# ln(dt) in the exponents' sums instead of a product of the rows with dt, in a Mamba-2 block with a feed-forward layer

### What does this kernel compute?

```python
dt = softplus(dt + dt_bias)
X = (hs * dt[..., None]).reshape(b, nchunk, CH, H, P)
A_cs = cumsum(A * dt, axis=-1)                   # within a chunk
Lmat = exp(segsum(A * dt))                       # exp(A_cs[l] - A_cs[s]), l >= s
Gm = einsum('bclhn,bcshn->bclsh', Cc, Bc)
Y_diag = einsum('bclsh,bcshp->bclhp', Gm * Lmat, X)
states = einsum('bclhn,bclhp->bchpn', B_decay, X)
...
y = Y_diag + Y_off + D * hs
# gate, norm by group, out projection, layernorm, residual, then a gated feed-forward layer
```

### Which lines change?

The product `xdt` is gone from the chunk loop, and the diagonal product reads the plain rows `hst`. The prologue takes the largest dt of each head, sums these over the heads as a bound, divides dt by it, takes ln, splits it into three bf16 parts and stores them. Each unit loads them as 12 more rows of the exponents' stationary matrix, so that the sums hold ln(dt/bound) too, and the Exp adds ln(bound) back as its bias. The state's product keeps dt in `to_end`.

```diff
-KS = KR + 12
+KN = KR + 3 * UP
+KS = KN + 3 * UP
...
+                sp.wait_ge(s_lnd, 3)
+                sp.wait_ge(s_lrest, 2)
+                for p3 in range(3):
+                    sp.dma_start(lnd_dram[p3].rearrange("J r q i l -> (J r q i) l"), lnd_part[p3][:, :])\
+                      .then_inc(s_lst, 16)
                 group(G - 2, 1, True)
...
                 pool.tensor_tensor(dt_s[:, :], zr[:, :], d[:, :], ALU.add).then_inc(s_dt, 1)
-                pool.wait_ge(s_tab, 2)
+                pool.wait_ge(s_lnd, 2)
+                pool.tensor_tensor(lnd_rest[:, :], lnd[:, :], lnd_part[0][:, :], ALU.subtract).then_inc(s_lrest, 1)
+                pool.wait_ge(s_lnd, 3)
+                pool.tensor_tensor(lnd_part[2][:, :], lnd_rest[:, :], lnd_part[1][:, :], ALU.subtract)\
+                    .then_inc(s_lrest, 1)
+                pool.wait_ge(s_tab, 1)
...
                 def decays():
+                    act.wait_ge(s_scaled, 1)
+                    act.activation(a["ln_bound"][:, :], bound[:, :], ACT.Ln).then_inc(s_lnb, 1)
+                    act.activation(lnd[:, :], scaled[:, :], ACT.Ln).then_inc(s_lnd, 1)
                     act.wait_ge(s_cum, 1)
...
+                    act.wait_ge(s_lnd, 1)
+                    act.activation(lnd_part[0][:, :], lnd[:, :], ACT.Copy).then_inc(s_lnd, 1)
                     act.wait_ge(s_cum, 3)
                     act.activation(part[0][:, :], banks(2, 2), ACT.Copy).then_inc(s_parta, 1)
...
                 group(2, True, True, True)
+                act.wait_ge(s_lrest, 1)
+                act.activation(lnd_part[1][:, :], lnd_rest[:, :], ACT.Copy).then_inc(s_lnd, 1)
...
                 def a_dt():
+                    dve.wait_ge(s_dt, 1)
+                    dve.reduce_max(most[:, :], dt_s[:, :], axis=mybir.AxisListType.X).then_inc(s_most, 1)
                     dve.wait_ge(s_dtv, 1)
...
+                    dve.wait_ge(s_bound, 1)
+                    dve.tensor_copy(bound[:, :], banks(0)[:, 0:1]).then_inc(s_inv, 1)
+                    dve.wait_ge(s_inv, 1)
+                    dve.reciprocal(inv_bound[:, :], bound[:, :]).then_inc(s_inv, 1)
+                    dve.wait_ge(s_inv, 2)
+                    dve.tensor_scalar(scaled[:, :], dt_s[:, :], inv_bound[:, :], DT_MIN, ALU.mult, ALU.max)\
+                       .then_inc(s_scaled, 1)
...
                 def tables():
-                    dve.tensor_copy(dts[:, 0, :, :, :].rearrange("p J c h -> p c J h"),
-                                    dt_t[:, :, :].rearrange("p c (J h) -> p c J h", J=G)).then_inc(s_tab, 1)
...
                 def cumulate():
+                    pe.wait_ge(s_most, 1)
+                    pe.wait_ge(s_dtv, 1)
+                    pe.wait_ge(s_par, 16 * 5)
+                    pe.matmul(banks(0)[:, 0:1], ones[:, :], most[:, :], start=True, stop=True).then_inc(s_bound, 1)
                     pe.wait_ge(s_adt, 1)
...
+                    pe.wait_ge(s_inv, 1)
                     for n in range(2):
...
+                    for p3 in range(3):
+                        lo = KN + UP * p3
+                        sp.dma_start(sums_st[lo:lo + UP, :, :], lnd_dram[p3, J, :, q, :, :].rearrange("r i l -> i r l"))\
                           .then_inc(s_sums, 16)
                     load_bcg(J, q, 0)
...
                     act.activation(m_t[c % 2][:, :, :], D.rearrange("p (r n) -> p r n", r=2), ACT.Exp,
-                                   scale=-1.0).then_inc(s_dexp, 1)
+                                   bias=a["ln_bound"][:, :], scale=-1.0).then_inc(s_dexp, 1)
...
-                def scale_dt(J, q, c):
-                    if c == 0:
-                        dve.wait_ge(s_tev, tile4(J, q, UP))
-                        dve.wait_ge(s_dts, 16 * J + 16)
-                    wait(dve, s_yd, done8(J, q, max(c - 1, 0)))
-                    dve.tensor_tensor(pairs(xdt[c % 2][:, :]), pairs(hst[:, c, :]), by_head(0, c, q),
-                                      ALU.mult).then_inc(s_xdt, 1)
...
-                    scale_dt(J, q, 0)
                     decay_products(J, q, 0)
...
-                        if c + 1 < NC:
-                            scale_dt(J, q, c + 1)
...
-                            pe.wait_ge(s_sums, 16 * 7 * (2 * J + q + 1))
+                            pe.wait_ge(s_sums, 16 * 10 * (2 * J + q + 1))
...
                         pe.wait_ge(s_m, done8(J, q, c) + 1)
-                        pe.wait_ge(s_xdt, done8(J, q, c) + 1)
...
-                                last = pe.matmul(YD[r * HD:(r + 1) * HD, tok(i)], xdt[s][:, x0:x0 + HD],
+                                last = pe.matmul(YD[r * HD:(r + 1) * HD, tok(i)], hst[:, c, x0:x0 + HD],
                                                  m_t[s][:, r, tok(i)], start=True, stop=True)
```

More of the change, by code:

```diff
@@ L40 @@
 EPS = 1e-5
+DT_MIN = 1e-37
 DFF = 1376
@@ L80, in build @@
         acs_dram = nc.dram_tensor("acs_scratch", (G, G, 3, 2, L), BF16, kind="Internal").ap()
-        dts_dram = nc.dram_tensor("dts_scratch", (G, P, 3, NC, 16), F32, kind="Internal").ap()
+        lnd_dram = nc.dram_tensor("lnd_scratch", (3, G, 2, 2, UP, L), BF16, kind="Internal").ap()
+        dts_dram = nc.dram_tensor("dts_scratch", (G, P, 2, NC, 16), F32, kind="Internal").ap()
         psum = ctx.enter_context(nc.psum_tensor("psum", [P, 8 * BANK], F32))
@@ L113, in build @@
         cpar = sb("cpar", [P, 2 * UP, TAPS + 2], F32)
+        ln_bound = sb("ln_bound", [P, 1], F32)
         def sem(name):
@@ L290, in prologue @@
     xT_hi, xT_lo, acc, ident, tri, ones = (a[n] for n in ("xT_hi", "xT_lo", "acc", "ident", "tri", "ones"))
-    dts_dram, w_main = a["dts_dram"], a["w_main"]
+    dts_dram, lnd_dram, w_main = a["dts_dram"], a["lnd_dram"], a["w_main"]
     w_hi, w_lo, w_raw, hb, mv, rstd, eps_t, x_sb, stats = (
@@ L316, in prologue @@
         to_end = sb("pto_end", [P, NC, HEADS], F32)
-        dts = sb("pdts", [P, 3, G, NC, 16], F32)
+        dts = sb("pdts", [P, 2, G, NC, 16], F32)
         adt = sb("padt", [P, NC, HEADS], F32)
@@ L320, in prologue @@
         rest = sb("prest", [HEADS, L], F32)
+        most = sb("pmost", [HEADS, 1], F32)
+        bound = sb("pbound", [P, 1], F32)
+        inv_bound = sb("pinv_bound", [P, 1], F32)
+        scaled = sb("pscaled", [HEADS, L], F32)
+        lnd = sb("plnd", [HEADS, L], F32)
+        lnd_part = [sb(f"plnd{n}", [HEADS, L], BF16) for n in range(3)]
+        lnd_rest = sb("plnd_rest", [HEADS, L], F32)
         cpar = [sb(f"pcpar{k}", [P, TAPS + 1], F32) for k in range(2)]
@@ L335, in prologue @@
         s_tab, s_tabst = sem("tab"), sem("tabst")
+        s_most, s_bound, s_inv, s_lnb = sem("most"), sem("bound"), sem("inv"), sem("lnb")
+        s_scaled, s_lnd, s_lrest, s_lst = sem("scaled"), sem("lnd"), sem("lrest"), sem("lst")
         s_part, s_parta, s_keep = sem("part"), sem("parta"), sem("keep")
@@ L412, in _ @@
                 sp.wait_ge(s_part, 16 * 48)
+                sp.wait_ge(s_lst, 16 * 3)
+                sp.wait_ge(s_lnb, 1)
                 sp.wait_ge(s_tabst, 16)
@@ L507, in decays @@
                 def decays():
+                    act.wait_ge(s_scaled, 1)
+                    act.activation(a["ln_bound"][:, :], bound[:, :], ACT.Ln).then_inc(s_lnb, 1)
+                    act.activation(lnd[:, :], scaled[:, :], ACT.Ln).then_inc(s_lnd, 1)
                     act.wait_ge(s_cum, 1)
-                    act.activation(dts[:, 2, :, :, :].rearrange("p J c h -> p c J h"),
+                    act.activation(dts[:, 1, :, :, :].rearrange("p J c h -> p c J h"),
                                    banks(2, 2).rearrange("p (c J h) -> p c J h", c=NC, J=G), ACT.Exp)\
@@ L648, in tables @@
                     dve.wait_ge(s_dec, 2)
-                    dve.tensor_tensor(dts[:, 1, :, :, :].rearrange("p J c h -> p c J h"),
+                    dve.tensor_tensor(dts[:, 0, :, :, :].rearrange("p J c h -> p c J h"),
                                       dt_t[:, :, :].rearrange("p c (J h) -> p c J h", J=G),
@@ L823, in heads @@
     w_main, banks = a["w_main"], a["banks"]
-    bcg_dram, acs_dram, dts_dram = a["bcg_dram"], a["acs_dram"], a["dts_dram"]
+    bcg_dram, acs_dram, lnd_dram, dts_dram = a["bcg_dram"], a["acs_dram"], a["lnd_dram"], a["dts_dram"]
     sums_mv, sums_st, half_st, cpar = (a[n] for n in ("sums_mv", "sums_st", "half_st", "cpar"))
@@ L840, in heads @@
         bcg = [sb(f"bcg{s}", [P, UP, 3, P], F32) for s in range(2)]
-        dts = sb("dts", [P, 3, NC, 16], F32)
+        dts = sb("dts", [P, 2, NC, 16], F32)
         m_t = [sb(f"m_t{s}", [P, 2, UC], F32) for s in range(2)]
         edec = [sb(f"edec{s}", [P, UC], F32) for s in range(2)]
-        xdt = [sb(f"xdt{s}", [P, UC], F32) for s in range(2)]
         xdec = [sb(f"xdec{s}", [P, UC], F32) for s in range(2)]
@@ L862, in heads @@
         s_d, s_dabs, s_dexp, s_e, s_eexp, s_m = (sem(n) for n in ("d", "dabs", "dexp", "e", "eexp", "m"))
-        s_xdt, s_xdec, s_carry, s_state = sem("xdt"), sem("xdec"), sem("carry"), sem("state")
```

(14 more changed lines are left out.)

### What did one profiled run look like?

One profiled execution on the slowest core, in us unless ns is written; L12 is line 12 of the kernel. 1 busy time (PEld: TensorE's weight loads), 2 busy tenths in 40 slices (PEclk: granted clock), 3 DMA queues, 4 the chain that ended last, 5 costly groups with the idle time before them and its releaser, 6 DMA issues. The chain is left out here.

```text
span 2050.8 us, 30966 instructions
## 1 busy us (share of the span) xinstructions
PE 1936.5 (94%) x10944; PEld 1539.9 (75%) x10944; DVE 1514.5 (74%) x1771; ACT 1128.3 (55%) x1456; POOL 530.4 (26%) x372
## 2 busy tenths in 40 slices
PE   6899999999999999999999999999999999978997
PEld 5687777777777777777777777777777777756886
DVE  7767787678768976797678858885879587974236
ACT  4445566556655665566457646664676467632133
POOL 1332260225012601351135113510341034200001
PEclk9999999999999999999999999999999999989999
DMA  3464323342224232332333333333323332411122
GB/s 99 128 170 139 131 88 94 95 144 88 91 91 135 94 98 95 117 107 93 100 109 105 107 100 109 105 101 101 113 87 115 105 113 84 150 56 42 50 63 93
DMA packets 101735, 210.59 MB, mean 103 GB/s; under 512 B 14512, under 2 KB 40752, under 8 KB 101616
## 3 DMA queue, kind: packets, MB, share of 16 engines
q1 hardware_dynamic: 99104, 204.32, 31.2%
q0 software_dynamic: 2512, 4.46, 0.7%
HBM read 191.70 MB, written 17.04 MB: 102 GB/s over the span
## 5 line engine op out<-in xcount | busy, mean ns | idle before, releaser
L58 PE MATMUL psum<-xT_hi,w_hi 128*128 128x512 f32 x1336 | 541.8, 406 | 23.6 <-DVE w_lo L988 9.2
L59 PE MATMUL psum<-xT_lo,w_hi 128*128 128x512 f32 x1336 | 522.8, 391 | 0.0
L60 PE MATMUL psum<-xT_hi,w_lo 128*128 128x512 f32 x1336 | 522.1, 391 | 0.0
L1304 POOL TENSOR_TENSOR hsc<-hb,cpar 128x1024 f32<-128x1024 f32 x64 | 137.3, 2145 | 891.6 <-ACT hb L1081 891.6
L1184 DVE SCALAR_TENSOR_TENSOR hb<-psum,cpar,hb 128x1023 f32<-128x1023 f32 x189 | 242.2, 1282 | 140.2 <-ACT hb L1062 135.6
L58 PEld LDWEIGHTS psum<-xT_hi,w_hi 128*128 128x128 f32 x1336 | 251.1, 188 | 105.2 <-issue 36.6
L60 PEld LDWEIGHTS psum<-xT_hi,w_lo 128*128 128x128 f32 x1336 | 251.1, 188 | 54.9
L59 PEld LDWEIGHTS psum<-xT_lo,w_hi 128*128 128x128 f32 x1336 | 251.5, 188 | 46.7
L1155 DVE TENSOR_TENSOR m_t<-m_t,bcg 128x1024 f32<-128x1024 f32 x128 | 206.9, 1617 | 15.2 <-ACT m_t L1016 14.4
L1011 ACT ACTIVATE psum<-psum 128x1024 f32<-128x1024 f32 x128 | 129.5, 1012 | 160.7 <-PE psum L1351 160.7
L66 PE MATMUL psum<-w_hi,g_hi 128*128 128x512 f32 x512 | 205.5, 401 | 3.8 <-DVE g_lo L1239 3.2
(11 more groups left out here) (143 smaller groups left out, 3141.1 us busy)
## 6 DMA issues: line engine op xcount, KB each, us to landing
bcg<-bcg_scratch SPq DMA_DIRECT2D x128, 768.0 KB, 4.4
w_raw<-w_main SPq DMA_DIRECT2D x256, 256.0 KB, 2.6
w_raw<-w_ffn SPq DMA_DIRECT2D x22, 256.0 KB, 2.6
w_raw<-w_down SPq DMA_DIRECT2D x22, 256.0 KB, 2.6
w_raw<-w_bcdt SPq DMA_DIRECT2D x17, 256.0 KB, 2.9
bcg_scratch<-hb SPq DMA_DIRECT2D x8, 512.0 KB, 3.2
bcg_scratch<-pb_st SPq DMA_DIRECT2D x8, 512.0 KB, 3.4
bcg_scratch<-pg_st SPq DMA_DIRECT2D x8, 512.0 KB, 4.6
```

The lines of the kernel that those rows point to most:

```text
L58: pe.matmul(out, w_hi[:, w], x_hi[:, kc, cols], start=(kc == 0), stop=False)
L59: pe.matmul(out, w_hi[:, w], x_lo[:, kc, cols], start=False, stop=False)
L60: last = pe.matmul(out, w_lo[:, w], x_hi[:, kc, cols], start=False, stop=(kc == KC - 1))
L1304: pool.tensor_tensor(hsc[:, 4 * q + i, :], hb[i % 2][:, :], cpar[:, 4 * q + i, TAPS + 1:TAPS + 2].to_broadcast([P, L]), ALU.mult).then_inc ...
```

### What were the times without the change?

| what | before |
|---|---|
| median of three runs (lowest to highest) | 2051.25 us (2049.37 to 2051.92) |
| time of the profiled execution | 2052.61 us |
| its span in the profile | 2050.8 us |
| busy: TensorE matmul (PE) | 1936.5 us, 94% |
| busy: its weight load (PEld) | 1539.9 us, 75% |
| busy: VectorE (DVE) | 1514.5 us, 74% |
| busy: ScalarE (ACT) | 1128.3 us, 55% |
| busy: GpSimd (POOL) | 530.4 us, 26% |

### What was expected?

The prediction took TensorE to bound the kernel where the change acts. From 2051.3 us it took off 13 us of TensorE's waits and added 3 us for the prologue, giving 2041 us, range 2031 to 2051.

### Did it help?

New time over old: 0.9838, so faster.

The kernel after takes 2017.27 us (2016.94 to 2020.21) against 2050.31 us for the kernel before, timed beside it: a ratio of 0.9838, with a 95% interval of 0.9827 to 0.9850. That is 33 us faster; 10 were forecast. The profiled execution's span is 2015.6 us, 35.2 us less than before.

What follows compares the result with a forecast made beforehand.

Steps and rivals of the forecast that it cites:

- TensorE is the bound: Where the change acts, TensorE is busy 1936.5 of 2050.8 us; VectorE's saving counts only where TensorE waits for it.
- the terms for `state` and `m_t`: In the chunk loop, TensorE's waits for state would shrink by about 6 us and those for m_t by 2.
- the meter: TensorE's own waits within the change's reach: 13.4 us for state, 7.1 us for m_t, 6.0 us for xdec.
- The head of a unit: At a unit's start, GpSimd's xdec no longer runs beside xdt; about 5 of TensorE's 6.0 us of waits go.
- The prologue was sized too low: Before the passes, ScalarE's Ln, table load and extra copy, and VectorE's steps before Ln, would add 3 us.
- the deeper sums and the three more loads: In each unit, three more small row sets loaded and a deeper contraction would cost TensorE nothing visible.
- The way to a slower kernel: Chunk chain held by ScalarE's Abs and Exp, so m_t waits lengthen; prologue costs 5 us: 2056 us; chance of slower 0.10.

### Why the direction was right and the size a third of it

The measured outcome is 33 us faster, and its main cause is a collision in the second unit of each pass. There GpSimd adds up squares over 1024 columns while VectorE makes `xdt`, the rows times dt, for the next chunk. Both of that product's operands lie in SBUF, and it took 2.88 us beside the add, against a median of 0.684. VectorE's queue fell behind for three chunks, its product for `m_t` ran into GpSimd's second add (3.19 us, against 1.66 in the kernel after), and TensorE waited for `state` and `m_t`. With only 24 of the 128 products put back into the kernel after, as dead work in just these chunks, it took 2049.79 us (ratio to the kernel before 0.9989, against 0.9838 without them). With the adds cut to one column and every product kept, the kernel before fell to 2018.54 us.

Point by point:

- **That TensorE is the bound, and VectorE's saving counts only where TensorE waits, was right.** The 64 products of first units, put back as dead work, cost about 4.5 us, though they are half of them, and nearly all of that stood at the units' heads.
- **The step that failed is the size of the terms for `state` and `m_t`, taken as 6 + 2 us.** In their place the trace shows 34.8 us: second units got shorter by 4.35 us in each of 8 passes. The forecast took one median product, 0.68 us, ahead of each of 8 waits. But the group's mean was 1008 ns and its longest 2884, so 129.0 - 128 x 0.684 = 41 us of the group were excess over the median. The three products of a second unit, 2.88 + 1.54 + 1.54 us, hold 3.9 us of excess (the two later ones beside GpSimd's xdec, with VectorE's queue already late), or 31 us in 8 passes, in exactly the chunks where TensorE waited. The median hid them. That 31 is close to the 34.8 is in part chance, as the second collision, that of `m_t`, adds 1.5 us a pass, and some of VectorE's delay is hidden: eight products of first units took 1.54 us too, and those units lost nothing.
- **The second half of that error is the meter.** The forecast took TensorE's matmul waits, 13.4 us for state and 7.1 us for m_t, as the most that could be had. They all went, but second units and units' heads together gained 40.7 us. Idle time between matmuls fell by only 25.6 us (2050.8 - 1936.5 before, 2015.6 - 1926.9 after) where the span fell by 35.2 us; the other 9.6 us came out of busy time, with the same work, and 8.8 of them out of the products with the state (126.3 to 121.2 us) and with xdec (123.6 to 119.9 us). So part of the waiting was booked as busy time. The weight loads showed more of it: their idle time ahead of the product with the state went from 32.2 to 12.0 us, ahead of the diagonal product from 57.1 to 49.4 us, and ahead of the product with xdec from 12.7 to 4.8 us, 35.8 us in all, where the idle time between these same matmuls went from 28.2 us to none. The Trainium skill, "Trainium Kernel Development and Optimization", Performance Expectations, warns that matmul busy time is a bad measure of the distance to roofline, since matmuls are pipelined, and names MFU (the matmuls' work as a share of the peak) and the busy share of the weight loads as the good ones. This trace agrees on the busy times: with the same work, that of the matmuls fell by 9.6 us and that of the weight loads by 3.7 us. That the idle time ahead of weight loads meters waits better is a reading of this case alone.
- **The head of a unit was right.** About 5 us were expected from xdec without xdt beside it; the heads gave 5.9 us, and TensorE's 6.0 us of waits for xdec went to none. With all products put back as dead work, the way from a first unit to the second was 39.39 us again, against 38.93 without them.
- **The prologue was sized too low, 3 us against 4.8.** The detour over Ln cost 1.14 us at TensorE, less than the 3. What made it more came from places that the forecast hadn't named: TensorE's longer wait for w_lo (the low part of the weights), which VectorE makes beside GpSimd's new subtraction, 1.3 us, and a fall of the clock, 1.6 us (below). Another 1.28 us were there before the Ln work and are scatter between runs: with the same prologue, four variants of the kernel after had 4.6 to 5.9 us in place of the 4.8. With all products put back as dead work, so that the prologue, the loads and TensorE's reading of the plain rows are what is left, the kernel was 0.22% slower than before.
- **That the deeper sums and the three more loads cost nothing that can be seen was right for TensorE's instructions:** 381 ns for a sum against 382.
- **The way to a slower kernel, a longer wait for m_t behind ScalarE's Abs and Exp, did not come about.** The wait behind the Exp did grow on VectorE, from 14.4 to 85.5 us, but not on TensorE: the matmul's wait for m_t went from 7.1 us to none. The Exp with its bias takes 1116 ns, against 1025, and that is hidden too: first units, which have it as well, took 38.50 us inside, against 38.49.

### What carries over to other kernels?

Where a group's mean stands well above its median, find the long ones and what runs beside them before pricing the group: the excess can sit on the path while the bulk is free. Here a VectorE product of 0.68 us with both operands in SBUF took 2.88 us beside a GpSimd add, so count GpSimd's instructions into the price of such a product, and look at which of the two can be moved, shortened or given a PSUM operand. Take TensorE's waits from the weight loads as well as from the matmuls, and compare like units of a loop with each other, since the first units here already ran at the speed that the second ones were to reach.

### What did the hardware show?

**VectorE is blocked by GpSimd, not slowed.** The 2.88 us product of the kernel before ended 0.56 us after GpSimd's add had ended (697.81 and 697.25 us), and in each of the eight passes it was 0.55 to 0.56 us. In the kernel after, `w_lo`, with both operands in SBUF as well, took 2.54 us and also ended 0.56 us after the add beside it (695.11 and 694.55 us). There a copy from PSUM and a sum with one operand in PSUM kept their 0.68 and 0.67 us beside such an add. It works both ways: xdec's median was 1507 ns with the products in place and 1058 ns without. The Trainium skill, "SBUF — State Buffer", Who interferes with whom, states that a VectorE instruction with two SBUF inputs contends with a GpSimd instruction that reads SBUF, while one with at most one SBUF input outside the 2-port modes does not, and that the lock is exclusive, so that whichever issued second blocks until the other is done; these rows agree. So does the run in which three dead VectorE instructions that read PSUM stood about where the three products had been: it took 2022.6 us, about 4 us more than the kernel after.

**The lag of the prologue, step by step.** Of the lag, 1.28 us are there by 46.85 us: 0.55 us, mostly from a later load of x, and the rest from more of the first projection's matmuls at the slower pace (0.43 us apart, against 0.23). This part isn't the change's: in four variants of the kernel after, which have the same prologue and dead VectorE instructions in the passes, the lag at 60 us lay between -0.3 and 0.9 us, and in the kernel before with the adds cut short it was 0.4. The Ln detour adds 1.14 us. Then the two w_lo splits take 3.22 us beside GpSimd's subtraction, where a pair took 1.28 us before, and TensorE waits 2.39 us for w_lo instead of 1.05. At the start of the first pass the granted clock differs, by the windows of the kernel after and of the kernel before:

```profile
173.00:177.00 4.00, 2.26 (x10) 1.52 (x9) 2.60 (x3) 1.30 (x2) 0.00 (x0) 1.00 0.37 110
177.00:181.00 4.00, 3.73 (x10) 2.95 (x11) 2.68 (x3) 1.89 (x3) 1.89 (x1) 0.57 0.11 24
```

```profile
169.00:173.00 4.00, 2.53 (x12) 1.75 (x10) 2.59 (x3) 1.03 (x2) 0.00 (x0) 1.00 0.37 109
173.00:177.00 4.00, 3.46 (x15) 2.92 (x16) 2.68 (x3) 2.16 (x3) 1.89 (x1) 1.00 0.21 59
```

The columns are the stretch, its length, the busy time of PE, PEld, DVE, ACT and POOL with the instruction counts, the granted clock, the DMA share and GB/s. After a wait on w_lo that both kernels have (2.0 us), TensorE ran at its lower level, 1.2 GHz, for most of the next 4 us in the kernel after (mean 0.57), and at 2.4 GHz (1.00) in the kernel before. The lag grew by some 1.6 us there, and the head of the first unit then made half a us of it good. The four variants show the same fall, 0.91 over 165 to 185 us, as the kernel after does; the kernel before with the adds cut short shows 1.00. The steps of 1.1 us for Ln, 1.3 us for w_lo and 1.6 us for this fall stand in all five profiles with the new prologue. Three of the variants, those with products put back, have one more fall, 0.79 over 92 to 100 us, which the kernel after hasn't (1.00). What in the prologue brings the falls about was not tried.
